# Spectral filter: row loads chunk by chunk behind their stores, column loads of two chunks in two parts

## The chip, the cores and the metric

The kernel runs on the 8 cores of one Trainium2 chip, one image on each. The cores don't exchange data. The time is the device time in microseconds of the slowest core. Three runs of the kernel before gave 534.58, 533.14 and 534.41 us, median 534.41 us.

## The reference

A network of four layers on an image of 96 channels and 56 x 56 pixels for each core. Layers 0 and 1 and the parts before and after stay as they are. What the change touches is the spectral filter of layer 2. In short:

```
t = t + attn2(layernorm(t))     # attn2: 1x1 up to 192 channels, batch norm, relu,
                                #   2-D FFT (56 x 56), relu of (diag * re, diag * im) + bias per channel,
                                #   inverse 2-D FFT, 1x1 down to 96 channels, batch norm
t = t + ffn2(layernorm(t))      # then layer 3: linear attention and a second ffn
```

## The kernel before, in words

All of this is inside one core. `filter_layer` (L1423) does the 2-D transform as two passes of 56-point transforms written as matrix products. The 56 lines of a pass are worked on in 7 chunks (`NC2`) of 8 lines (`NB2`). Between the passes the data are turned through DRAM, since the next pass wants another axis on the partitions.

**First pass.** For each chunk TensorE makes `up` (L1514) and `dft1` (L1527), ScalarE copies the product to `rowf` (L1595), and SyncE stores `rowf` to DRAM: one store of 786 KB for each of chunks 0 to 5 (L1489), three stores of a third each for chunk 6 (L1495).

**Turn.** SyncE waits until every store has landed (L1498). Then it loads the columns (`load_columns`, L1454): chunk 0 in four DMAs, each other chunk in two, one for the real and one for the imaginary part, each into 56 partitions as 8 pieces of 768 bytes. Two buffers `colin` (R = 2) take the chunks in turn, so chunk 2 waits until TensorE has used chunk 0 (L1502). Meanwhile TensorE runs 14 matrix products whose result nobody reads (`stay_warm`, L156, `TURN_WAIT`; each is two records of the profile).

**Second pass.** For each chunk `dft2` (L1544), folding on VectorE, `inv1` (L1558), copy to `images` on ScalarE (L1605), `down` (L1570), copy to `colout` (L1612), and ScalarE issues the store to DRAM (L1615). Only half of the spectrum is kept: 5 frequencies of chunk 0 and 4 of each other chunk.

**Second turn.** ScalarE waits for all seven stores and then issues 16 row loads (`load_rows`, L1464 to L1472): four for chunk 0, two for each other chunk, each into 64 partitions as pieces of 384 bytes. When every engine has issued its last instruction the block ends; semaphores are cleared and all engines meet at a barrier (`clear`, L2124 to L2132). Only then `late_layers` (L1712) begins: TensorE runs 14 more `stay_warm` products, waits for the rows and makes `inv2` (L1782), and VectorE adds its result to `x_cols` (L1939).

The order on each engine is written out by hand. SyncE and ScalarE each have a DMA queue of their own; one instruction of theirs issues one DMA. PSUM banks are handed out in the order of `filter_products` (L1407).

Of the kernel before, what the change touches and what calls it, by code (L numbers as in the profile page):

```python
# [14 lines left out]
B, C, H, W = 8, 96, 56, 56  # L15
CORES = B
T = H * W
# [3 lines left out]
CH = 8 * W  # L21
# [40 lines left out]
HF = 192  # L62
RI = 64
KF = RI + W
NB2 = 8
NC2 = W // NB2
KH = W // 2 + 1
KHP = 32
# [4 lines left out]
KEPT = [len(chunk) for chunk in HALVES]  # L73
FIRST = [sum(KEPT[:n]) for n in range(NC2)]
# [19 lines left out]
WARM_COLS = 320  # L94
IMAGE_WAIT, NORM_WAIT = 2, 1
BAND_WAIT, CENTRE_WAITS, MASK_WAIT = 5, (1, 1, 2, 2), 9
SPREAD_WAIT, TURN_WAIT = 25, 14
PRODUCT_WAIT, MOMENTS_WAIT, VALUE_WAIT = 1, 2, 2


# [55 lines left out]
def stay_warm(nc, s, out, count):  # L156


    for _ in range(count):
        nc.tensor.matmul(out[:, 0:WARM_COLS], s.k["ident"][:, :], s.small_consts[:, 0:WARM_COLS], start=True,  # L160
                         stop=True)
# [1245 lines left out]
def filter_products():  # L1407
    keys = []
    up = [[("up", n, i) for i in range(4)] for n in range(NC2)]
    dft = [[("dft1", n, i) for i in range(3)] for n in range(NC2)]  # L1410
    keys += up[0]
    for n in range(NC2):
        keys += (up[n + 1] if n + 1 < NC2 else []) + dft[n]
    spec = [[("dft2", n, i) for i in range(4)] for n in range(NC2)]
    back = [[("inv1", n, i) for i in range(-(-KEPT[n] // 2))] for n in range(NC2)]
    keys += spec[0]
    for n in range(NC2):
        keys += (spec[n + 1] if n + 1 < NC2 else []) + back[n] + ([("down", n - 1)] if n else [])
    keys += [("down", NC2 - 1)]
    return keys  # L1420


def filter_layer(nc, s):  # L1423
# [6 lines left out]
    with ExitStack() as ctx:  # L1430
# [3 lines left out]
        def sem(name):  # L1434
            return ctx.enter_context(nc.semaphore(name))
# [8 lines left out]
        colout = [sb(f"colout{i}", [128, max(KEPT), C]) for i in range(R)]  # L1444
        mirrored = [sb(f"mirrored{i}", [128, 2, HF]) for i in range(R)]

        gaps_clear, impulse, padded = sem("gaps_clear"), sem("impulse"), sem("padded")
        turn_first = sem("turn_first")
        rowf_stored = [sem(f"rowf_stored{i}") for i in range(R)]
        colin_loaded = [sem(f"colin_loaded{i}") for i in range(R)]  # L1450
        colout_stored = [sem(f"colout_stored{i}") for i in range(R)]
        local = [gaps_clear, impulse, padded, turn_first, *rowf_stored, *colin_loaded, *colout_stored]

        def load_columns(eng, n):  # L1454
            split = NB2 // 2 if n == 0 else NB2
            for a in range(0, NB2, split):
                for part in range(2):
                    dram = s.turn_dram[0]
                    src = bass.AP(dram.tensor, dram.offset + (part * RI + n * NB2 + a) * W * HF,
                                  [(HF, W), (W * HF, split), (1, HF)])  # L1460
                    eng.dma_start(colin[n % R][part * RI:part * RI + W, a:a + split, :], src).then_inc(
                        turn_first if n == 0 and a == 0 else colin_loaded[n % R], 16)

        def load_rows(eng, n):  # L1464
            split = NB2 // 4 if n == 0 else NB2 // 2
            for a in range(0, NB2 // 2, split):
                for part in range(2):
                    dram = s.turn_dram[1]
                    src = bass.AP(dram.tensor, dram.offset + (part * RI + n * NB2 + 2 * a) * KHP * C,
                                  [(C, 2 * KHP), (2 * KHP * C, split), (1, C)])  # L1470
                    eng.dma_start(s.rowin[n][part * RI:(part + 1) * RI, a:a + split, :], src).then_inc(
                        s.rows_first if n == 0 and a == 0 else s.rows_loaded[n], 16)  # L1472

        with nc.Block(no_gpsimd_drain=True) as block:
            @block.gpsimd
            def _(pool):
                for i in range(R):
                    nc.gpsimd.memset(colin[i][:], 0.0).then_inc(gaps_clear, 1)
                pool.wait_ge(gaps_clear, R)

            @block.sync
            def _(sp):
                sp.wait_ge(gaps_clear, R)
                sp.dma_start(s.turn_dram[1][:, KH:KHP, :], colin[0][:, 0:KHP - KH, 0:C]).then_inc(padded, 16)
                for n in range(NC2):
                    if n + 1 < NC2:
                        for i in range(3):
                            moved(sp, ("dft1", n, i))
                        sp.dma_start(s.turn_dram[0][:, n * NB2:(n + 1) * NB2, :],  # L1489
                                     rowf[n % R][:]).then_inc(rowf_stored[n % R], 16)  # L1490
                    else:
                        for i in range(3):
                            moved(sp, ("dft1", n, i))
                            rows = s.turn_dram[0][:, n * NB2:(n + 1) * NB2, :].rearrange("p n h -> p (n h)")
                            sp.dma_start(rows[:, 512 * i:512 * (i + 1)], rowf[n % R][:].rearrange(  # L1495
                                "p n h -> p (n h)")[:, 512 * i:512 * (i + 1)]).then_inc(rowf_stored[n % R], 16)
                for i in range(R):
                    sp.wait_ge(rowf_stored[i], 16 * ((NC2 - i + R - 1) // R + (2 if i == (NC2 - 1) % R else 0)))  # L1498
                sp.wait_ge(padded, 16)
                for n in range(NC2):  # L1500
                    if n >= R:
                        full(sp, ("dft2", n - R, 3))  # L1502
                    load_columns(sp, n)

            @block.tensor
            def _(pe):
# [23 lines left out]
                def dft2(n):  # L1530
                    if n == 0:
                        pe.wait_ge(s.twists_loaded, 16 * len(TWISTS))
                    for i in range(4):
                        key = ("dft2", n, i)
                        take(pe, key)
                        if n == 0 and i == 0:
                            stay_warm(nc, s, ps(key), TURN_WAIT)
                        if n == 0 and i < 2:
                            pe.wait_ge(turn_first, 32)
                        else:  # L1540
                            pe.wait_ge(colin_loaded[n % R], 32 * (n // R + 1))
                        for e in range(2):
                            f = n * NB2 + 2 * i + e
                            last = nc.tensor.matmul(ps(key)[:, e * HF:(e + 1) * HF], k["m2"][:, f * 128:(f + 1) * 128],  # L1544
                                                    colin[n % R][:, 2 * i + e, :], start=True, stop=True)
                        last.then_inc(filled(key), 1)
# [34 lines left out]
                for n in range(NC2):  # L1581
# [3 lines left out]
                    if n:  # L1585
                        down(n - 1)
                down(NC2 - 1)
            @block.scalar
            def _(act):
                for n in range(NC2):  # L1590
# [29 lines left out]
                    if n:  # L1620
                        lowered(n - 1)
                lowered(NC2 - 1)
                for i in range(R):
                    act.wait_ge(colout_stored[i], 16 * ((NC2 - i + R - 1) // R))
                act.wait_ge(padded, 16)
                for n in range(NC2):
                    load_rows(act, n)
            @block.vector
            def _(dve):
                link = chain(dve, s.dve_step)  # L1630
# [81 lines left out]
def late_layers(nc, s, x_out):  # L1712
# [7 lines left out]
    with ExitStack() as ctx:  # L1720
# [12 lines left out]
        hq_pool, hq_act, hq_dve = sem("hq_pool"), sem("hq_act"), sem("hq_dve")  # L1733
        gram, gram_k = sb("gram", [C + 1, C + 1]), sb("gram_k", [C + 1, C])
        kv, kvw, allw = sb("kv", [C, C]), sb("kvw", [C, C]), sb("allw", [C + 1, C])
        local = [act1_ready, lifted, added, hq_pool, hq_act, hq_dve, s.rows_first, *s.rows_loaded]
        on_pool, on_act, on_dve = 0, 1, 2

        xt = {"1": sb("xt_first", [PR, NPR, C]), "2": s.xt}
# [13 lines left out]
        with nc.Block(no_gpsimd_drain=True) as block:  # L1753
# [18 lines left out]
            def _(pe):  # L1772
                def inv2(n):

                    take(pe, ("inv2", n))
                    for e in range(NB2 // 2):
                        if n == 0 and e == 0:
                            stay_warm(nc, s, ps(("inv2", n)), TURN_WAIT)
                            pe.wait_ge(s.rows_first, 32)
                        if e == (NB2 // 4 if n == 0 else 0):  # L1780
                            pe.wait_ge(s.rows_loaded[n], 32)
                        last = nc.tensor.matmul(ps(("inv2", n))[0:C, 2 * e * W:2 * (e + 1) * W], s.rowin[n][:, e, :],  # L1782
                                                k["fi"][:, :], start=True, stop=True)
                    last.then_inc(filled(("inv2", n)), 1)

# [287 lines left out]
def program(nc, x_in, x_out, consts):  # L2073
    s = Shared()
    with ExitStack() as ctx:
# [3 lines left out]
        def sem(name):  # L2079
            return ctx.enter_context(nc.semaphore(name))  # L2080
# [25 lines left out]
        s.xt, s.xq = sb("xt", [PR, NPR, C + 1]), sb("xq", [C, T], F8)  # L2106
        s.x_cols_tile = sb("x_cols", [KP, T])
        s.x_cols = s.x_cols_tile[0:C, :]
        s.rowin = [s.x_cols_tile[:, (n + 1) * CH - NB2 // 2 * C:(n + 1) * CH].rearrange("p (e c) -> p e c", c=C)
                   for n in range(NC2)]  # L2110
        s.rows_first, s.rows_loaded = sem("rows_first"), [sem(f"rows_loaded{i}") for i in range(NC2)]
        s.squares = [sb(f"squares{i}", [PR, 4 * C]) for i in range(2)]
        s.sums, s.std, s.rstd = sb("sums", [PR, NPR]), sb("std", [PR, NPR]), sb("rstd", [PR, NPR])
        with ExitStack() as filter_scope:
# [202 lines left out]
```

## Time and profile before

| what | value |
|---|---|
| median of three runs | 534.41 us |
| the profiled execution | 530.65 us |
| its span, slowest core (core 0) | 528.9 us |
| spans of the eight cores | 521.7 to 528.9 us |
| TensorE busy in the span | 461.6 us (87%) |
| first pass, first `up` to last `dft1` | 329.9 to 369.9 us |
| turn and second pass | 369.9 to 424.3 us |
| second turn, last `down` to first `inv2` | 424.3 to 448.4 us |

All rows are of core 0 of one execution. L numbers are lines of the kernel before. A time on its own is microseconds from the span's start. The product that keeps TensorE warm counts as busy, so the 87% holds time in which nothing is computed.

### The profile page before, as it was taken

The numbers are of one execution on the slowest core, as the hardware profiler recorded it, in microseconds if no ns is written. First come the engines' busy times: TensorE is split into PE (matmuls) and PEld (weight loads), VectorE is DVE, ScalarE is ACT, GpSimd is POOL, SyncE is SP. The second block draws the span as 40 slices with busy tenths as digits, with TensorE's granted clock in tenths as the row PEclk, the third lists the DMA queues.
The fourth block names the chain that finished last, engine by engine and source line by source line (L and its number), as shares of the span: only waits on it lengthen the run. The fifth ranks groups of instructions, "written<-read, shape, count | busy, mean of one in ns | idle before, by whom it ended". The sixth has DMA issues, their size and how long they took to land. (4 is left out here: it accounts for less than half of the span.)

```text
span 528.9 us, 7448 instructions; the slowest of 8 cores (521.7 to 528.9 us)
## 1 busy us (share of the span) xinstructions
PE 461.6 (87%) x2827; PEld 355.6 (67%) x2827; DVE 289.2 (55%) x600; ACT 159.3 (30%) x323; POOL 52.7 (10%) x41
## 2 busy tenths in 40 slices
PE   2899989999999966699998997999799908889983
PEld 1598768768796744345966765866599905758651
DVE  4798799855681553353234227433144200998697
ACT  4420312301201111234511115134022300597395
POOL 7200422000000000015400000100000000120021
PEclk9689998999999989889689898799999957999998
DMA  8800000713064345047950610134775041000002
GB/s 239 282 2 1 0 0 1 199 39 115 1 184 126 103 132 161 0 143 201 294 201 1 146 37 1 40 151 165 183 170 137 30 105 31 2 1 2 0 14 79
DMA packets 34151, 49.19 MB, mean 93 GB/s; under 512 B 6260, under 2 KB 29892, under 8 KB 33284
## 3 DMA queue, kind: packets, MB, share of 16 engines
q1 hardware_dynamic: 29268, 45.92, 30.2%
q10 hardware_dynamic: 4848, 2.80, 1.9%
q8 instruction: 23, 0.38, 0.3%
q14 instruction: 12, 0.10, 0.1%
HBM read 30.39 MB, written 18.32 MB: 92 GB/s over the span
## 5 line engine op out<-in xcount | busy, mean ns | idle before, releaser
L160 PE MATMUL psum<-small_consts 128*128 128x320 f32 x176 | 58.9, 485 | 27.1 <-PEq L2132 17.8
L512 PE MATMUL psum<-stream_high,wconv_high 128*98 128x392 f32 (+1 forms) x248 | 81.5, 328 | 0.0
L512 PE MATMUL psum<-stream_low,wconv_high 128*98 128x392 f32 (+1 forms) x248 | 80.6, 325 | 0.0
L512 PE MATMUL psum<-stream_high,wconv_low 128*98 128x392 f32 (+1 forms) x248 | 80.4, 324 | 0.0
L160 PEld LDWEIGHTS psum<-small_consts 128*128 128x128 f32 x176 | 35.6, 212 | 43.2 <-issue 24.4
L553 PE MATMUL psum<-band,vt 112*32 112x336 f32 (+6 forms) x312 | 40.7, 646 | 7.0 <-DMA band<-image 7.0
L512 PEld LDWEIGHTS psum<-stream_high,wconv_high 128*98 128x98 f32 x248 | 41.7, 168 | 6.0 <-issue 2.2
L512 PEld LDWEIGHTS psum<-stream_high,wconv_low 128*98 128x98 f32 x248 | 41.8, 169 | 4.1
L512 PEld LDWEIGHTS psum<-stream_low,wconv_high 128*98 128x98 f32 x248 | 41.8, 169 | 3.9
L553 PEld LDWEIGHTS psum<-band,vt 112*32 112x32 f32 x312 | 22.2, 131 | 24.7 <-issue 21.7
L757 DVE TENSOR_TENSOR logit<-psum,logit 98x392 f32<-98x392 f32 (+1 forms) x16 | 11.8, 738 | 32.4 <-PE psum L512 32.1
L1767 POOL CAST hq<-act 128x448 fp8e5<-128x448 f16 x14 | 10.1, 724 | 179.7 <-DVE act L1973 149.1
L1637 DVE SCALAR_TENSOR_TENSOR hid<-psum,small_consts 128x384 f32<-128x384 f32 x28 | 15.6, 557 | 20.5 <-PE psum L1514 18.9
L617 ACT ACTIVATE xn<-psum 32x392 f32<-32x392 f32 x24 | 11.7, 489 | 47.2 <-PE psum L553 46.9
L1514 PEld LDWEIGHTS psum<-small_consts,twice 97*128 97x128 f32 x112 | 21.9, 218 | 4.7 <-issue 4.7
L1939 DVE SCALAR_TENSOR_TENSOR x_cols<-psum,small_consts,x 96x448 f32<-96x448 f32 x7 | 7.2, 1041 | 32.5 <-PE psum L1782 32.5
L1514 PE MATMUL psum<-small_consts,twice 97*128 97x192 f32 x112 | 22.7, 365 | 2.0 <-PEq L2132 2.0
L1544 PE MATMUL psum<-colin,m 128*128 128x192 f32 x112 | 19.8, 328 | 2.7 <-DMA colin<-turn 2.7
L1595 ACT ACTIVATE rowf<-psum 128x512 f32<-128x512 f32 x21 | 12.5, 597 | 29.5 <-PE psum L1527 29.5
L1883 ACT ACTIVATE squares<-psum 112x384 f32<-112x384 f32 x21 | 10.5, 498 | 34.2 <-PE psum L1797 33.8
L1544 PEld LDWEIGHTS psum<-colin,m 128*128 128x128 f32 x112 | 18.1, 190 | 3.4 <-issue 3.2
L1650 DVE TENSOR_SCALAR mirrored<-psum,small_consts 128x384 f32<-128x384 f32 (+1 forms) x14 | 8.4, 602 | 21.7 <-PE psum L1544 21.7
(265 smaller groups left out, 819.9 us busy)
## 6 DMA issues: line engine op xcount, KB each, us to landing
band<-image SPq DMA_DIRECT2D x30, 224.0 KB, 3.8
image<-prob SPq DMA_DIRECT2D x12, 392.0 KB, 4.6
turn<-rowf SPq DMA_DIRECT2D x6, 768.0 KB, 3.3
colin<-turn SPq DMA_DIRECT2D x12, 336.0 KB
m<-m_in SPq DMA_DIRECT2D x1, 3584.0 KB, 20.2
band<-image SPq DMA_DIRECT2D x12, 176.0 KB, 3.4
ma<-ma_in SPq DMA_DIRECT2D x1, 1856.0 KB, 24.3
band<-taps_in SPq DMA_DIRECT2D x1, 1372.0 KB, 12.2
```

The lines of the kernel that those rows point to most:

```text
L160: nc.tensor.matmul(out[:, 0:WARM_COLS], s.k["ident"][:, :], s.small_consts[:, 0:WARM_COLS], start=True, stop=True)
L512: last = nc.tensor.matmul(ps(key)[0:2 * TAPS, 0:2 * pairs * QV], wconv[w][:, first:first + 2 * TAPS], rows if pairs == QC else rows[:, :, ...
L553: last = nc.tensor.matmul(ps(("av", h, yb, k))[at:at + HD, (lo - y0) * W:(hi + 1 - y0) * W], vt[:, p, HD * h:HD * h + HD], rhs, start=(i = ...
L617: return nc.scalar.activation(out, in_, ACT.Copy)
L757: nc.vector.tensor_tensor(dst, as_logits(ps(key), r), dst, ALU.add).then_inc(emptied(key), 1)
L1514: last = nc.tensor.matmul(ps(key)[:, e * HF:(e + 1) * HF], w, k["w1f"][0:C + 1, :], start=True, stop=True)
L1544: last = nc.tensor.matmul(ps(key)[:, e * HF:(e + 1) * HF], k["m2"][:, f * 128:(f + 1) * 128], colin[n % R][:, 2 * i + e, :], start=True, s ...
L1595: nc.scalar.activation(rowf[n % R][:].rearrange("p n h -> p (n h)")[:, 512 * i:512 * (i + 1)], ps(("dft1", n, i)), ACT.Copy).then_inc(empt ...
L1637: nc.vector.scalar_tensor_tensor(out=hid[n % R][:, 2 * i:2 * i + 2, :], in0=ps(key)[:, 0:2 * HF].rearrange("p (n h) -> p n h", h=HF), scal ...
L1650: folded = nc.vector.tensor_scalar(other, ps(mirror)[:, o:o + count * HF], 0.0, k["sign"][:, :], ALU.max, ALU.mult)
L1767: nc.gpsimd.tensor_copy(hq[n % 2][:, on_pool, :], act1[n % 2][:, on_pool, :], saturate=False).then_inc(hq_pool, 1)
L1883: nc.scalar.activation(squares[i][n % 2][:, :], ps(("turned" + i, n))[0:PR, 0:4 * C], ACT.Square).then_inc(squared[i], 1)
```

## The change

Four edits in the filter and one where its rows are used.

- **Columns.** Before SyncE stores chunk 5 it waits until the stores of chunks 3 and 4 have landed. Then it loads the first 40 of the 56 lines of chunks 0 and 1 (four DMAs into 40 partitions each). After all stores have landed only the last 16 lines of these two chunks are left to load. Chunk 0 is no longer split in halves. `TURN_WAIT` goes from 14 to 11.
- **Rows.** SyncE issues the row loads, four for each chunk, as soon as that chunk's store has landed; each goes into the 4 partitions (5 for chunk 0) that the chunk's frequencies fill, as 28 pieces of 384 bytes. ScalarE issues only two of the last chunk. They stand behind all column loads in SyncE's order.
- **Padding.** The padding of the row tile is no longer stored to DRAM as zeros and loaded with the rows; GpSimd clears the whole tile `x_cols` (one memset, 128 x 3136) at the start of the filter.
- **Warm products.** Eight follow the last `down` (`REST_WAIT`), and three stand ahead of `inv2` (`ROWS_WAIT`) where 14 stood.
- **Wait for the rows.** One semaphore `rows_moved` counts all 28 loads, and the first `inv2` waits for all of them.

```diff
-SPREAD_WAIT, TURN_WAIT = 25, 14
+SPREAD_WAIT, TURN_WAIT, REST_WAIT, ROWS_WAIT = 25, 11, 8, 3
+AHEAD = 4
...
+        def load_columns(eng, n, w0, w1):
+            for part in range(2):
+                dram = s.turn_dram[0]
+                src = bass.AP(dram.tensor, dram.offset + ((part * RI + n * NB2) * W + w0) * HF,
+                              [(HF, w1 - w0), (W * HF, NB2), (1, HF)])
+                eng.dma_start(colin[n % R][part * RI + w0:part * RI + w1, :, :], src).then_inc(colin_loaded[n % R], 16)
+
+        def load_rows(eng, n, part):
+            dram = s.turn_dram[1]
+            for parity in range(2):
+                src = bass.AP(dram.tensor, dram.offset + ((part * RI + parity) * KHP + FIRST[n]) * C,
+                              [(C, KEPT[n]), (2 * KHP * C, W // 2), (1, C)])
+                at = part * RI + parity * KHP + FIRST[n]
+                eng.dma_start(s.rowin[at:at + KEPT[n], :, :], src).then_inc(s.rows_moved, 16)
...
+                nc.gpsimd.memset(s.x_cols_tile[:, :], 0.0).then_inc(gaps_clear, 1)
...
-                sp.dma_start(s.turn_dram[1][:, KH:KHP, :], colin[0][:, 0:KHP - KH, 0:C]).then_inc(padded, 16)
                 for n in range(NC2):
+                    if n == AHEAD + 1:
+                        sp.wait_ge(rowf_stored[AHEAD % R], 16 * (AHEAD // R + 1))
+                        sp.wait_ge(rowf_stored[(AHEAD - 1) % R], 16 * ((AHEAD - 1) // R + 1))
+                        for early in range(R):
+                            load_columns(sp, early, 0, n * NB2)
...
-                    load_columns(sp, n)
+                    load_columns(sp, n, (AHEAD + 1) * NB2 if n < R else 0, W)
+                sp.wait_ge(gaps_clear, R + 1)
+                for n in range(NC2):
+                    sp.wait_ge(colout_stored[n % R], 16 * (n // R + 1))
+                    load_rows(sp, n, 0)
+                    if n + 1 < NC2:
+                        load_rows(sp, n, 1)
...
                 down(NC2 - 1)
+                take(pe, "rest")
+                stay_warm(nc, s, ps("rest"), REST_WAIT)
...
-                for i in range(R):
-                    act.wait_ge(colout_stored[i], 16 * ((NC2 - i + R - 1) // R))
-                act.wait_ge(padded, 16)
-                for n in range(NC2):
-                    load_rows(act, n)
+                act.wait_ge(gaps_clear, R + 1)
+                act.wait_ge(colout_stored[(NC2 - 1) % R], 16 * ((NC2 - 1) // R + 1))
+                load_rows(act, NC2 - 1, 1)
...
+                    if n == 0:
+                        stay_warm(nc, s, ps(("inv2", n)), ROWS_WAIT)
+                        pe.wait_ge(s.rows_moved, 64 * NC2)
                     for e in range(NB2 // 2):
-                        if n == 0 and e == 0:
-                            stay_warm(nc, s, ps(("inv2", n)), TURN_WAIT)
-                            pe.wait_ge(s.rows_first, 32)
-                        if e == (NB2 // 4 if n == 0 else 0):
-                            pe.wait_ge(s.rows_loaded[n], 32)
...
-        s.rowin = [s.x_cols_tile[:, (n + 1) * CH - NB2 // 2 * C:(n + 1) * CH].rearrange("p (e c) -> p e c", c=C)
-                   for n in range(NC2)]
+        s.rowin = s.x_cols_tile[:, T - W // 2 * C:].rearrange("p (e c) -> p e c", c=C)
```

## Rows read from the trace of the kernel before

**Rows 1.** Page: engine totals (busy, share, instructions) and TensorE's granted clock in 40 slices.

```profile
PE 461.6 (87%) x2827; PEld 355.6 (67%) x2827; DVE 289.2 (55%) x600; ACT 159.3 (30%) x323; POOL 52.7 (10%) x41
...
PEclk9689998999999989889689898799999957999998
```

**Rows 2.** Waits, 370 to 450 us: who waited for whom, us in total, times, longest.

```profile
DVE x_cols L1939 <- PE psum L1782: 32.5, 1, 32.5
...
PE psum L160 <- PEq L2132: 14.4, 1, 14.4
...
PE psum L1544 <- DMA colin<-turn: 2.7, 2, 1.5
```

**Rows 3.** Timeline, 405 to 450 us: start, length, engine, line, operation [idle before].

```profile
420.63 3.71 PE L1570 MATMUL psum<-small_consts,images 96*128 96x96 f32 x32
...
423.12 0.33 ACTq L1615 DMA_DIRECT2D turn<-colout  x1
...
424.90 0.33 ACTq L1615 DMA_DIRECT2D turn<-colout  x1
426.80 10.62 ACTq L1471 DMA_DIRECT2D x_cols<-turn  x16
...
438.76 9.75 PE L160 MATMUL psum<-small_consts 128*128 128x320 f32 x28 [14.42 <-PEq L2132]
...
448.35 1.70 PE L1782 MATMUL psum<-small_consts,x_cols 128*96 128x112 f32 x16
```

**Rows 4.** Timeline, 368 to 406 us.

```profile
368.02 0.32 SPq L1489 DMA_DIRECT2D turn<-rowf  x1
...
369.72 7.70 PE L160 MATMUL psum<-small_consts 128*128 128x320 f32 x28
...
373.51 30.60 SPq L1461 DMA_DIRECT2D colin<-turn  x16
...
377.25 1.46 PE L1544 MATMUL psum<-colin,m 128*128 128x192 f32 x8
...
379.89 1.54 PE L1544 MATMUL psum<-colin,m 128*128 128x192 f32 x8 [1.17 <-DMA colin<-turn]
...
382.93 2.84 PE L1544 MATMUL psum<-colin,m 128*128 128x192 f32 x16 [1.50 <-DMA colin<-turn]
...
385.60 2.35 PE L1558 MATMUL psum<-ma,hid 128*96 128x128 f32 x20
```

**Rows 5.** DMA issues by line: ns to issue one, min/median/max, and first and last start.

```profile
L1461 SPq DMA_DIRECT2D colin<-turn x16: 307/418/460, 373.5 to 403.7; - x16
L1471 ACTq DMA_DIRECT2D x_cols<-turn x16: 622/637/659, 426.8 to 436.8; - x16
L1615 ACTq DMA_DIRECT2D turn<-colout x7: 326/326/350, 395.1 to 424.9; - x7
L1489 SPq DMA_DIRECT2D turn<-rowf x6: 319/320/344, 342.1 to 368.0; - x6
```

**Rows 6.** DMA issues of the page: KB each, median us from issue to landing.

```profile
turn<-rowf SPq DMA_DIRECT2D x6, 768.0 KB, 3.3
...
turn<-colout ACTq DMA_DIRECT2D x6, 192.0 KB, 1.9
x_cols<-turn ACTq DMA_DIRECT2D x12, 96.0 KB, 2.7
```

**Rows 7.** Packets, MB, share of 16 engines: 363.3-366.9, 374.3-382.7, 382.5-387.0, 427.5-439.3 us.

```profile
DMA packets 144, 0.79 MB, mean 218 GB/s; under 512 B 16, under 2 KB 16, under 8 KB 144
...
q1 hardware_dynamic: 1879, 1.38, 78.0%
...
q1 hardware_dynamic: 924, 0.69, 68.7%
...
q10 hardware_dynamic: 3840, 1.38, 50.8%
```

**Rows 8.** Stretches: us, busy PE, PEld, DVE, ACT, POOL, PE's clock, DMA share, GB/s.

```profile
366.90:368.60 1.70, 1.70 (x5) 0.74 (x5) 0.00 (x0) 1.18 (x3) 0.00 (x0) 1.00 0.03 10
368.60:373.20 4.60, 4.60 (x16) 2.87 (x16) 0.00 (x0) 1.39 (x3) 0.00 (x0) 1.00 0.88 342
...
425.00:430.00 5.00, 0.00 (x0) 0.00 (x0) 0.00 (x0) 0.00 (x0) 0.00 (x0) 0.57 0.25 66
...
440.00:445.00 5.00, 5.00 (x15) 3.36 (x14) 0.00 (x0) 0.00 (x0) 0.00 (x0) 0.72 0.01 3
```

More of the change, by code:

```diff
@@ L1418, in filter_products @@
         keys += (spec[n + 1] if n + 1 < NC2 else []) + back[n] + ([("down", n - 1)] if n else [])
-    keys += [("down", NC2 - 1)]
+    keys += [("down", NC2 - 1), "rest"]
     return keys
@@ L1445, in filter_layer @@
         mirrored = [sb(f"mirrored{i}", [128, 2, HF]) for i in range(R)]
-        gaps_clear, impulse, padded = sem("gaps_clear"), sem("impulse"), sem("padded")
-        turn_first = sem("turn_first")
+        gaps_clear, impulse = sem("gaps_clear"), sem("impulse")
         rowf_stored = [sem(f"rowf_stored{i}") for i in range(R)]
@@ L1451, in filter_layer @@
         colout_stored = [sem(f"colout_stored{i}") for i in range(R)]
[L1452 to L1472, printed above, removed]
+        local = [gaps_clear, impulse, *rowf_stored, *colin_loaded, *colout_stored]
+        def load_columns(eng, n, w0, w1):
[11 more added lines that the diff above has]
+                eng.dma_start(s.rowin[at:at + KEPT[n], :, :], src).then_inc(s.rows_moved, 16)
         with nc.Block(no_gpsimd_drain=True) as block:
@@ L1478, in _ @@
                     nc.gpsimd.memset(colin[i][:], 0.0).then_inc(gaps_clear, 1)
-                pool.wait_ge(gaps_clear, R)
+                nc.gpsimd.memset(s.x_cols_tile[:, :], 0.0).then_inc(gaps_clear, 1)
+                pool.wait_ge(gaps_clear, R + 1)
             @block.sync
@@ L1498, in _ @@
                     sp.wait_ge(rowf_stored[i], 16 * ((NC2 - i + R - 1) // R + (2 if i == (NC2 - 1) % R else 0)))
-                sp.wait_ge(padded, 16)
                 for n in range(NC2):
@@ L1537, in dft2 @@
                             stay_warm(nc, s, ps(key), TURN_WAIT)
[L1538 to L1541, printed above, removed]
+                        pe.wait_ge(colin_loaded[n % R], 32 * (n // R + 2))
                         for e in range(2):
@@ L1735, in late_layers @@
         kv, kvw, allw = sb("kv", [C, C]), sb("kvw", [C, C]), sb("allw", [C + 1, C])
-        local = [act1_ready, lifted, added, hq_pool, hq_act, hq_dve, s.rows_first, *s.rows_loaded]
+        local = [act1_ready, lifted, added, hq_pool, hq_act, hq_dve, s.rows_moved]
         on_pool, on_act, on_dve = 0, 1, 2
@@ L1775, in inv2 @@
                     take(pe, ("inv2", n))
+                    if n == 0:
+                        stay_warm(nc, s, ps(("inv2", n)), ROWS_WAIT)
+                        pe.wait_ge(s.rows_moved, 64 * NC2)
                     for e in range(NB2 // 2):
-                        if n == 0 and e == 0:
-                            stay_warm(nc, s, ps(("inv2", n)), TURN_WAIT)
-                            pe.wait_ge(s.rows_first, 32)
-                        if e == (NB2 // 4 if n == 0 else 0):
-                            pe.wait_ge(s.rows_loaded[n], 32)
-                        last = nc.tensor.matmul(ps(("inv2", n))[0:C, 2 * e * W:2 * (e + 1) * W], s.rowin[n][:, e, :],
+                        last = nc.tensor.matmul(ps(("inv2", n))[0:C, 2 * e * W:2 * (e + 1) * W], s.rowin[:, n * NB2 // 2 + e, :],
                                                 k["fi"][:, :], start=True, stop=True)
@@ L2108, in program @@
         s.x_cols = s.x_cols_tile[0:C, :]
-        s.rowin = [s.x_cols_tile[:, (n + 1) * CH - NB2 // 2 * C:(n + 1) * CH].rearrange("p (e c) -> p e c", c=C)
-                   for n in range(NC2)]
-        s.rows_first, s.rows_loaded = sem("rows_first"), [sem(f"rows_loaded{i}") for i in range(NC2)]
+        s.rowin = s.x_cols_tile[:, T - W // 2 * C:].rearrange("p (e c) -> p e c", c=C)
+        s.rows_moved = sem("rows_moved")
         s.squares = [sb(f"squares{i}", [PR, 4 * C]) for i in range(2)]
```

## The prediction

> **What bounds the kernel now.** I read the page first. TensorE is busy 87% of the span, but its clock is down to 5 and 7 tenths in two slices next to each other, the 33rd and 34th of 40 [rows 1]. The view of waits says why: TensorE waits 14.4 us, once, for L2132, the barrier at the filter's end, and VectorE 32.5 us for the first `inv2` [rows 2]. The timeline shows the order [rows 3]. The last `down` ends at 424.34. The last store of `colout` is issued at 424.90, and the first row load at 426.80, so that store had landed. ScalarE then issues 16 row loads until 437.42, and TensorE starts 1.34 us later, at 438.76: the barrier and the clearing. So what holds the block open is ScalarE issuing, not the data. Then come 28 records of `stay_warm` until about 448.3. The reader is to see that two waits stand one behind the other here. Of the 24.0 us from 424.34 to 448.35, TensorE needs none to compute.
>
> The first turn is shorter [rows 4]. The warm products end at about 377.2, `dft2` of chunk 0 starts at 377.25 and stops twice for columns (1.17 and 1.50 us). Chunk 1's `dft2` starts at 382.93 and `inv1` of chunk 0 at 385.60. From there TensorE has work without a gap to 424.34, so a shift at 385.60 goes through to the end. After `inv2` VectorE and TensorE follow a fixed order, so a shift at 448.35 goes through too.
>
> **Row part.** What is removed: 16 issues of 0.637 us on ScalarE behind the last store [rows 5], in all 10.62 us [rows 3], and 11 of 14 warm products. What is added is SyncE's 26 issues and ScalarE's 2. SyncE's stand behind its column loads, the last of which is issued at 403.7 plus one issue time, about 404.2 [rows 5]. Chunks 0 and 1 are stored by then and the others come about every 6 us, so SyncE, which needs at most 4 x 0.64 = 2.6 us for a chunk, is never behind until the last two. The price of one new issue isn't in the trace. The nearest rows are 0.32 us (a store) and 0.64 us (a row load); I take 0.64, the row of the same kind.
>
> Chunk 5's store is issued at 423.12 and lands 1.9 us later [rows 3, 6], at 425.05. SyncE issues its four loads until 427.6, and its two of chunk 6 until 428.9. ScalarE's two run beside it, 426.80 to 428.1. The block now ends at 428.9 where it was 437.42. With the same 1.34 us TensorE starts at 430.25. It makes 6 warm records. At the full clock one takes 7.5/28 = 0.267 us [rows 4], so they end at 431.85. The last load, issued at 428.3, lands 2.7 us later [rows 6], at 431.0, so it is covered. `inv2` starts at 431.85 and not 448.35: **-16.5 us**. With issues of 0.32 the block ends with ScalarE's at 428.1: -17.3.
>
> TensorE's clock is a step of its own. Before, the granted level is 0.57 on average over 425 to 430 [rows 8]. That is 1.00 (2.4 GHz) until 425.7 and 0.50 (1.2 GHz) after, TensorE being idle from 424.34. It is back at 442.8, 4.0 us after TensorE began again (0.72 over 440 to 445). The eight warm products after `down` (16 x 0.267 = 4.3 us) carry TensorE to 428.6, and it starts again at 430.25, so I take it that the level stays. If it falls, half of 4.0 us is lost: +2.0, less what VectorE hides.
>
> Clearing `x_cols` costs GpSimd some 3 us (two memsets of 1536 columns are far from anyone's path), and the padding store goes: I put both at 0. Their cover is 75 us long.
>
> **Column part.** Chunk 4's store is issued 5.2 us before chunk 5's at 368.02 and lands 3.3 us later [rows 4, 6], about 366.1. Four early loads at 0.42 us [rows 5] go out until 367.9, so store 5 isn't held back by issuing. Behind SyncE's new wait stand only stores 5 and 6, whose data aren't ready sooner. But the loads carry 0.98 MB, ahead of 1.57 MB of stores in the same queue. The two stores already keep the DMA engines at 88% with 342 GB/s [rows 8]. Before them is a gap of about 1.8 us (from 367.05, some 0.9 us after the first early issue, to 368.84) that the loads can fill.
>
> How long do the loads take? Nearly all of chunks 0 and 1 (1.38 MB) took 78.0% of 16 engines over 8.4 us [rows 7], which is 7.5 us of the 14 engines that such a load uses (why 14 stands below), or 184 GB/s, so 0.98 MB needs 5.3 us. From below, at the stores' 342 GB/s, it is 2.9 us. From above, at the whole 4.5 us of chunk 2's stretch for 0.69 MB, it is 6.4 us. I take 5.3, from loads of the same pieces. The last store then lands 5.3 - 1.8 = 3.5 us later. Without that, the rest of chunk 0 (two small loads, the second issued at 373.9) would land 2.6 us later at 376.5. With it, `dft2` starts at 380.0. The halt inside chunk 0 and that before chunk 1 are gone, two chunks take 5.6 us, and `inv1` of chunk 0 starts at 385.6, exactly as before: **0.0**. The bounds are -2.4 and +1.1.
>
> Something else is late, though. Eleven warm products end at 369.72 + 22 x 0.267 = 375.6, and TensorE then stands idle for 4.4 us. After 1.4 us of idleness the level fell in rows 8, so I take it to fall here, and to be back after 4.0 us of work: **+2.0 us**.
>
> **Sum.** -16.5 + 0.0 + 2.0 = -14.5 us. The profiled execution, 530.65 us, would take 516.1. The runs' median is 3.8 us above the profiled one, and I take the saving off it: 534.4 - 14.5 = **519.9 us**.
>
> **A rule against it.** The packet counts tell how many engines share a DMA: a store of 128 pieces shows 144 packets, 16 of them tiny, and two column loads of 448 pieces show 924, 14 tiny ones for each [rows 7]. So 128 partitions went over 16 engines and 56 over 14. The Trainium skill (DMA: Bandwidth & Descriptors, "Why a DMA increments its semaphore by 16 and not by 1") says that the largest number up to 16 that divides the slowest dimension of both sides is taken, and that these are the lowest-numbered engines. The trace agrees for 128, 56 and 64 (3840 packets are 3584 pieces and 16 for each of 16 loads). By that rule 40 partitions would go over 10 engines, and 4 over 4.
>
> **Rivals.**
> - **Loads on few engines** (24%). If the number of engines has to divide that of the partitions, as 16 divides 128 and 14 divides 56, then 40 partitions get 10 engines and 4 get 4. The early loads take 5.3 x 14/10 = 7.4 us and `dft2` starts at 382.1: +2.1. A piece of a row takes 0.508 x 16 x 11.8/3840 = 25 ns [rows 7]. The last 8 loads on the same four engines need 8 x 28 x 25 ns = 5.6 us from 426.1, landing about 432.1: +0.3. Time 522.3 us.
> - **Stores not delayed** (22%), if loads and stores share the engines at no cost. Then `dft2` starts at 376.5, 3.5 us earlier, and the idle time of 0.9 us keeps the clock: -2.0 more. Chunk 2's columns may be 0.3 late. Time 514.7 us. Against it stand the busy DMA rows.
> - **Row pieces slow when crowded** (8%). If each takes the 53.5 ns of a column piece (0.687 x 16 x 4.5/924), the last lands at 426.1 + 12.0 + 0.4 = 438.5, and the clock falls as well: 6.65 + 2 us worse, 528.6 us.
> - **Slower than before** (3%). The same crowd on four engines, which with 2.0 us lost to the clock twice decides from a landing at 444.35 on: 426.1 + 224t + 0.4 gives t = 80 ns. At 120 ns the rows land at 453.4: about 543 us. A row piece at 25 ns speaks against it.
> - **The loads don't run behind their stores** (3%): SyncE gets to them only after 426.8, say because a wait is for all. 26 issues of 0.64 end at 443.4, and `inv2` starts at 446.4: -2 + 2, and 2 more with the clock at half, time 536.4. Its place in SyncE's order speaks against it.
>
> **How the numbers follow.** My forecast has 40%. The range 513.5 to 527 holds it, the first two rivals and the unknown issue price: 86%. Its own range is 517 to 522. A difference under 0.3% can't be told from none. Faster 0.94, same 0.02 (between the third and fourth rival), slower 0.04.
>
> **What would show it.** `inv2` starts at about 432 plus the shift of the columns; the gap of TensorE at the barrier is near 1.6 us and not 14.4. Last store of `rowf` landing near 377 and not 373.5; a fall of the clock between 376 and 384. SyncE's row loads in seven groups from 404 on. It is wrong if the last store lands on time (then better), if the row loads land after 434, or if the clock is at half in `inv2`.

## The result: 6 us faster, not 14.5

The changed kernel takes 528.0 us (median of four runs, 526.6 to 528.8) where the one before takes 534.0 (four runs): ratio 0.987, 95% interval 0.984 to 0.990. Forecast were 519.9 us, with a range of 513.5 to 527.0, which ends below the result. So the sign was right and the size less than half.

The stretch ahead of the filter takes a different time in every execution: the filter's first `up` starts anywhere from 323.6 to 336.3 us on the cores of these traces. I therefore compare stretches inside each core and give the median over the eight cores. T is the end of the last `dft1`.

| us, median of 8 cores | before | changed | forecast | difference |
|---|---|---|---|---|
| T to SyncE's first column load after the stores (the last store has landed) | 3.5 | 9.0 | 7.0 | +5.5 |
| T to `dft2` of chunk 0 | 7.6 | 12.5 | 10.1 | +5.0 |
| T to `inv1` of chunk 0 | 16.0 | 20.4 | 17.7 | +4.4 |
| T to the end of the last `down` | 55.0 | 60.8 | 57.0 | +5.8 |
| issue of the last `colout` store to its landing | 1.9 | 5.2 | 1.9 | +3.3 |
| last `down` to the first `inv2` | 24.0 | 11.6 | 7.5 | -12.4 |
| first `inv2` to the end | 80.6 | 81.6 | 80.6 | +1.0 |

The parts add up to +5.8 - 12.4 + 1.0 = -5.6 us, against the 6.0 us of the timed runs.

**The profile after.** The wait at the barrier [rows 2] has shrunk from 14.4 to 3.9 us, and TensorE's wait for columns has grown from 2.7 to 6.6. These are the changed kernel's waits, 365 to 450 us:

```profile
DVE x_cols L1942 <- PE psum L1785: 20.2, 1, 20.2
...
PE psum L1547 <- DMA colin<-turn: 6.6, 2, 5.5
...
PE psum L161 <- PEq L2134: 3.9, 1, 3.9
```

Its timeline of the first turn answers to [rows 4]:

```profile
371.17 2.67 SPq L1459 DMA_DIRECT2D colin<-turn  x4
...
373.95 0.34 SPq L1490 DMA_DIRECT2D turn<-rowf  x1
...
374.34 3.28 SPq L1496 DMA_DIRECT2D turn<-rowf  x3
...
374.79 6.08 PE L161 MATMUL psum<-small_consts 128*128 128x320 f32 x22
...
382.88 12.52 SPq L1459 DMA_DIRECT2D colin<-turn  x8
...
386.39 8.17 PE L1547 MATMUL psum<-colin,m 128*128 128x192 f32 x32 [5.52 <-DMA colin<-turn]
...
394.40 2.35 PE L1561 MATMUL psum<-ma,hid 128*96 128x128 f32 x20
```

The four early loads take 2.67 us to issue, not 1.7. The stores that follow them land late, and SyncE issues its next load 6.7 us after the last store's issue (376.21), where it was 3.0. The 32 records of `dft2` take 8.17 us; at full speed two chunks take 5.6. The granted clock (last but two column) tells why:

```profile
375.00:380.00 5.00, 5.00 (x20) 3.51 (x19) 0.00 (x0) 0.59 (x1) 0.00 (x0) 1.00 0.97 312
380.00:385.00 5.00, 0.88 (x4) 0.29 (x2) 0.00 (x0) 0.00 (x0) 0.00 (x0) 1.00 0.41 140
385.00:390.00 5.00, 3.61 (x11) 3.61 (x12) 0.56 (x1) 0.00 (x0) 0.00 (x0) 0.51 0.22 35
390.00:395.00 5.00, 5.00 (x28) 5.00 (x28) 3.52 (x7) 0.00 (x0) 0.00 (x0) 0.81 0.33 79
```

After 5.5 us of idleness TensorE works at the half level (1.2 GHz) in 385 to 390. The packets of 371 to 383 us and the landing times of the DMAs issued in it:

```profile
DMA packets 1897, 2.57 MB, mean 214 GB/s; under 512 B 104, under 2 KB 1384, under 8 KB 1896
...
turn<-rowf SPq DMA_DIRECT2D x1, 768.0 KB, 7.0
turn<-rowf SPq DMA_DIRECT2D x3, 256.0 KB, 6.7
```

Of the 104 tiny packets 64 belong to the four stores (16 each, as in [rows 7]). That leaves 40 for four early loads: 10 engines each. A store landed after 3.3 us before [rows 6], and now after 7.

The second turn, answering to [rows 3]:

```profile
430.73 3.71 PE L1573 MATMUL psum<-small_consts,images 96*128 96x96 f32 x32
...
435.00 0.33 ACTq L1621 DMA_DIRECT2D turn<-colout  x1
440.40 0.79 ACTq L1467 DMA_DIRECT2D x_cols<-turn  x2
...
442.69 3.13 PE L161 MATMUL psum<-small_consts 128*128 128x320 f32 x6 [3.91 <-PEq L2134]
...
445.65 2.19 PE L1785 MATMUL psum<-small_consts,x_cols 128*96 128x112 f32 x16
```

ScalarE waits from the last store's issue at 435.00 to 440.40 for it to land, 5.4 us where it was 1.9. The six warm records that follow take 3.13 us, half speed again.

Behind the warm records TensorE then still waits for the rows, on six of the eight cores. Core 2 waits longest, 2.91 us:

```profile
434.15 3.35 PE L161 MATMUL psum<-small_consts 128*128 128x320 f32 x6 [4.73 <-PEq L2134]
440.42 1.85 PE L1785 MATMUL psum<-small_consts,x_cols 128*96 128x112 f32 x9 [2.91 <-DMA x_cols<-turn]
```

The last row piece ends 10.3 to 14.3 us after the last `down` (median 10.9, from the packets' times), and on every core `inv2` starts 0.6 to 1.0 us behind it. The forecast had the rows in after 6.7 us.

### The profile page after: what moved, and what is told of

Read it like the earlier page. It is cut to its first block and busy times, and to the rows that moved or that the text cites. A ratio compares the mean times of both kernels' runs of the same rounds, so it can differ in the third digit from the quotient of the medians.

```text
span 527.0 us, 7438 instructions; the slowest of 8 cores (518.7 to 527.0 us)
## 1 busy us (share of the span) xinstructions
PE 466.1 (88%) x2815; PEld 357.5 (68%) x2815; DVE 289.3 (55%) x600; ACT 159.2 (30%) x323; POOL 55.3 (10%) x42
## 5 line engine op out<-in xcount | busy, mean ns | idle before, releaser
L513 PE MATMUL psum<-stream_high,wconv_high 128*98 128x392 f32 (+1 forms) x248 | 81.3, 328 | 0.0
L161 PE MATMUL psum<-small_consts 128*128 128x320 f32 x164 | 57.4, 499 | 17.7 <-DMA small_consts<-small_in 10.4
L161 PEld LDWEIGHTS psum<-small_consts 128*128 128x128 f32 x164 | 33.8, 217 | 33.8 <-issue 14.9
L554 PEld LDWEIGHTS psum<-band,vt 112*32 112x32 f32 x312 | 22.4, 132 | 24.2 <-issue 20.4
L1547 PE MATMUL psum<-colin,m 128*128 128x192 f32 x112 | 22.2, 359 | 6.6 <-DMA colin<-turn 6.6
L1772 POOL CAST hq<-act 128x448 fp8e5<-128x448 f16 x14 | 10.1, 723 | 168.5 <-DVE act L1976 137.9
L1642 DVE SCALAR_TENSOR_TENSOR hid<-psum,small_consts 128x384 f32<-128x384 f32 x28 | 15.6, 558 | 19.3 <-PE psum L1520 17.7
L618 ACT ACTIVATE xn<-psum 32x392 f32<-32x392 f32 x24 | 11.8, 491 | 46.7 <-PE psum L554 46.4
L1547 PEld LDWEIGHTS psum<-colin,m 128*128 128x128 f32 x112 | 20.8, 213 | 7.3 <-DMA colin<-turn 6.0
L1520 PEld LDWEIGHTS psum<-small_consts,twice 97*128 97x128 f32 x112 | 20.6, 208 | 4.7 <-issue 4.7
L1520 PE MATMUL psum<-small_consts,twice 97*128 97x192 f32 x112 | 21.5, 350 | 2.0 <-PEq L2134 2.0
L1601 ACT ACTIVATE rowf<-psum 128x512 f32<-128x512 f32 x21 | 12.5, 597 | 28.2 <-PE psum L1533 28.2
L1611 ACT ACTIVATE images<-psum 96x512 f32<-96x512 f32 (+1 forms) x15 | 8.6, 579 | 38.5 <-PE psum L1561 38.5
L1911 ACT ACTIVATE sum<-psum 128x448 f16<-128x448 f32 x42 | 19.6, 545 | 0.0
## 6 DMA issues: line engine op xcount, KB each, us to landing
band<-taps_in SPq DMA_DIRECT2D x1, 1372.0 KB, 13.1
```

Of the source, the lines that this page charges most:

```text
L513: last = nc.tensor.matmul(ps(key)[0:2 * TAPS, 0:2 * pairs * QV], wconv[w][:, first:first + 2 * TAPS], rows if pairs == QC else rows[:, :, ...
L554: last = nc.tensor.matmul(ps(("av", h, yb, k))[at:at + HD, (lo - y0) * W:(hi + 1 - y0) * W], vt[:, p, HD * h:HD * h + HD], rhs, start=(i = ...
L618: return nc.scalar.activation(out, in_, ACT.Copy)
L1520: last = nc.tensor.matmul(ps(key)[:, e * HF:(e + 1) * HF], w, k["w1f"][0:C + 1, :], start=True, stop=True)
L1601: nc.scalar.activation(rowf[n % R][:].rearrange("p n h -> p (n h)")[:, 512 * i:512 * (i + 1)], ps(("dft1", n, i)), ACT.Copy).then_inc(empt ...
L1642: nc.vector.scalar_tensor_tensor(out=hid[n % R][:, 2 * i:2 * i + 2, :], in0=ps(key)[:, 0:2 * HF].rearrange("p (n h) -> p n h", h=HF), scal ...
```

## The experiments

All times of a row below belong together: timed median, ratio to the kernel before (timed beside it) with its interval, and medians over the cores of the trace.

| kernel | us | ratio | T to last `down` | last `down` to `inv2` | after |
|---|---|---|---|---|---|
| before | 534.0 | | 55.0 | 24.0 | 80.6 |
| changed | 528.0 | 0.987 (0.984-0.990) | 60.8 | 11.6 | 81.6 |
| rows alone | 523.2 | 0.978 (0.970-0.986) | 55.5 | 12.4 | 81.3 |
| columns alone | 538.7 | 1.010 (1.006-1.013) | 60.8 | 23.9 | 80.6 |
| rows merged | 529.2 | 0.991 (0.988-0.994) | 60.8 | 13.1 | 81.5 |
| 22 warm products | 527.3 | 0.989 (0.981-0.997) | 58.1 | 11.6 | 81.5 |
| 32 lines, a chunk sooner | 519.7 | 0.973 (0.968-0.978) | 53.2 | 12.3 | 81.7 |
| rows in three groups | 518.6 | 0.969 (0.963-0.975) | 54.9 | 10.2 | 81.5 |
| 32 lines, same place | 525.0 | 0.981 (0.976-0.987) | 57.8 | 11.9 | 81.4 |
| both mended | 516.7 | 0.969 (0.964-0.974) | 53.3 | 10.6 | 80.6 |
| last three held | 526.6 | 0.988 (0.984-0.993) | 55.0 | 14.6 | 81.3 |

### Each part alone

```diff
 # rows alone: the changed kernel, columns as before (chunk 0 in halves again)
-SPREAD_WAIT, TURN_WAIT, REST_WAIT, ROWS_WAIT = 25, 11, 8, 3
+SPREAD_WAIT, TURN_WAIT, REST_WAIT, ROWS_WAIT = 25, 14, 8, 3
...
-                        for early in range(R):
-                            load_columns(sp, early, 0, n * NB2)
...
 # columns alone: the kernel before
-SPREAD_WAIT, TURN_WAIT = 25, 14
+SPREAD_WAIT, TURN_WAIT, ROWS_WAIT = 25, 11, 14
...
+                        for early in range(R):
+                            load_columns(sp, early, 0, n * NB2)
...
```

Expected of the rows alone: 

> The changed kernel with the column loads of the kernel before (no early loads, chunk 0 in halves, 14 warm products at the first turn); the row loads stay behind their stores. Theory (the two parts act on their own): in the medians over the eight cores of the two traces the first inv2 starts 11.6 us after the last down and not 24.0 us, and what follows it takes 1.0 us more, so this kernel gains 11.4 us on the kernel before, 522.6 us if that is 534.0, and is 5.4 us faster than the change. TensorE reaches the end of the last down 55.0 us after the last dft1 and not 60.8 us. Rival (the row loads on SyncE also hold up the column phase): the last down stays later than 57 us after the last dft1, and the time is 525 us or more.

Expected of the columns alone: 

> The kernel before with only the column edit: first 40 lines of chunks 0 and 1 loaded ahead of chunk 5's store, 11 warm products at the first turn; the row loads and the padding as before, with 14 warm products ahead of inv2. Theory (the early loads stand ahead of the last stores in the same queue): the last store lands 8.9 us after the last dft1 and not 3.5 us, the last down ends at 60.8 us and not 55.0 us, and the kernel is slower than before by 5.8 us, 539.8 us if that is 534.0. Rival (the column loss comes from the row loads): no change, 534 us.

Both came as the theory said: 523.2 (522.6 expected) and 538.7 (539.8). So the row part gains about 11 us and the column part loses about 5. The column loss is all there without the new row loads, and the late landing of the last store is all there without the early column loads: 4.7 us in the rows alone, 1.9 in the columns alone. Timeline of the rows alone:

```profile
424.13 0.33 ACTq L1621 DMA_DIRECT2D turn<-colout  x1
429.47 0.80 ACTq L1470 DMA_DIRECT2D x_cols<-turn  x2
431.80 2.42 PE L161 MATMUL psum<-small_consts 128*128 128x320 f32 x6 [3.90 <-PEq L2134]
```

### What the clock costs in the column part

```diff
-SPREAD_WAIT, TURN_WAIT, REST_WAIT, ROWS_WAIT = 25, 11, 8, 3
+SPREAD_WAIT, TURN_WAIT, REST_WAIT, ROWS_WAIT = 25, 22, 8, 3
```

> The changed kernel with 22 warm products at the first turn instead of 11, which carry TensorE from the last dft1 to where the columns land, some 11.6 us later. Theory (part of the column loss is TensorE's clock, which falls in the idle time): dft2 of chunk 0 starts at the same place, at the full level instead of the half one, and the kernel gains 1 to 2 us, 526.5 us. Rival (the clock costs nothing here because chunk 2's columns then arrive late instead): the last down ends where it did, 60.8 us after the last dft1, and the time is 528 us.

`dft2` of chunk 0 starts at the same place (12.3 us after T), and its two chunks take 5.47 us:

```profile
368.14 12.01 PE L161 MATMUL psum<-small_consts 128*128 128x320 f32 x44
...
380.62 5.47 PE L1547 MATMUL psum<-colin,m 128*128 128x192 f32 x32 [0.48 <-DMA colin<-turn]
```

`inv1` comes 2.8 us sooner, the last `down` 2.7 us. The timed gain, 0.7 us, is smaller than its interval can tell, so the size rests on the traces. The rival is out: chunk 2's columns are late in both kernels and don't eat the gain.

### Bytes or engines ahead of the last stores

```diff
 # 32 lines, same place
-AHEAD = 4
+AHEAD, EARLY = 4, 32
...
-                            load_columns(sp, early, 0, n * NB2)
+                            load_columns(sp, early, 0, EARLY)
...
-                    load_columns(sp, n, (AHEAD + 1) * NB2 if n < R else 0, W)
+                    load_columns(sp, n, EARLY if n < R else 0, W)
...
 # 32 lines, a chunk sooner
-AHEAD = 4
+AHEAD = 3
```

Expected at the same place: 

> The changed kernel with 32 instead of 40 lines loaded early, at the same place (ahead of chunk 5's store); the other 24 lines follow after all stores. Theory (40 partitions go over 10 engines, 32 over 16, so an engine has 64 pieces of 768 bytes ahead of the stores and not 128): the last store lands about 6 us after the last dft1 and not 9.0, and the time is 2 to 3 us under that of the change, 525.5 us. Rival (it is the bytes, a fifth less): the last store lands at 8 us or later, and the time is within 1 us of the change, 527.5 us.

Expected a chunk sooner: 

> The changed kernel with the early loads one chunk sooner: 32 lines of chunks 0 and 1 ahead of chunk 4's store instead of 40 ahead of chunk 5's. Theory (early loads cost what they keep the last stores waiting; the earlier ones hold up store 4 only, and 32 partitions go over 16 DMA engines where 40 went over 10): the last store lands 3.5 to 5 us after the last dft1 and not 9.0 us, dft2 starts at about 7.5 us and not 12.5, the last down ends at about 54 us, and the time is 6 us under that of the change, 522 us. Rival (any early load costs as much wherever it stands, since the same DMA work has to be done before the columns are complete): the last store lands later than 7 us and the time is 527 us or more.

At the same place SyncE's first load after the stores comes 6.1 us after T and not 9.0, with a fifth fewer bytes: bytes alone would give some 7.9 (5.5 x 0.8 + 3.5). The packets of 364 to 375 us of this kernel count the engines:

```profile
DMA packets 1665, 2.38 MB, mean 216 GB/s; under 512 B 128, under 2 KB 1152, under 8 KB 1664
```

128 less the stores' 64 is 64: 16 engines for each load into 32 partitions. The time came as the theory said, 525.0 us (525.5 expected).

A chunk sooner, the last stores aren't held up at all: 3.5 us, as before. Both chunks are complete at once, and the last `down` comes 1.8 us sooner than in the kernel before. This is the early load that pays: 519.7 us (522 expected). Its timeline:

```profile
355.32 1.81 SPq L1459 DMA_DIRECT2D colin<-turn  x4
...
363.58 1.77 SPq L1496 DMA_DIRECT2D turn<-rowf  x3
364.12 6.08 PE L161 MATMUL psum<-small_consts 128*128 128x320 f32 x22
367.84 16.59 SPq L1459 DMA_DIRECT2D colin<-turn  x10
371.53 5.47 PE L1547 MATMUL psum<-colin,m 128*128 128x192 f32 x32 [1.33 <-DMA colin<-turn]
```

### Row loads ahead of the last stores

```diff
 # rows merged (columns as in the changed kernel)
+        groups = ((0, 0), (1, 4), (5, 6))
...
 # rows in three groups (columns as before)
+        groups = ((0, 0), (1, 3), (4, 6))
...
 # both: one DMA over the partitions of chunks a to b, behind the stores of the last two of them
-                for n in range(NC2):
-                    sp.wait_ge(colout_stored[n % R], 16 * (n // R + 1))
-                    load_rows(sp, n, 0)
+                for a, b in groups:
+                    stored(sp, a, b)
+                    load_rows(sp, a, b, 0)
...
 # last three held (seven groups, columns as before)
-                    sp.wait_ge(colout_stored[n % R], 16 * (n // R + 1))
+                    for m in ((n,) if n < 4 else (5, 6)):
+                        sp.wait_ge(colout_stored[m % R], 16 * (m // R + 1))
```

Expected of the merged rows: 

> The changed kernel with its row loads in three groups of chunks instead of seven: chunk 0, chunks 1 to 4 in one (16 partitions) and chunks 5 and 6 in one (8 partitions), 12 DMAs and not 28, the same pieces. Theory (a load into 4 partitions goes over 4 DMA engines, these are the same four for all, and the last stores queue up behind the row loads there): the last store lands 1.9 us after its issue and not 5.3 us, the first inv2 starts about 7.0 us after the last down and not 11.6 us, and the time is 4.6 us under that of the change, 523.4 us. Rival (the crowd is one of bytes or pieces, or the time is set by SyncE's issuing and the barrier): the last store still lands 4 us or more after its issue, and the time is 527 to 528 us.

This failed: 529.2 us and not 523.4. The last store landed 6.5 us after its issue, later than in the changed kernel, which is the rival's sign. But it doesn't decide between them, for the edit had put 1792 pieces (chunks 1 to 4) on the engines when chunk 4's store had landed, just ahead of the last two stores. The next two kernels keep the engines free there.

Expected of the three groups: 

> Columns as in the kernel before (14 warm products), row loads in three groups: chunk 0, chunks 1 to 3 (12 partitions), chunks 4 to 6 (12 partitions), so that none is under way when the last two stores are issued. Theory (row pieces still queued hold up the last stores): the last store lands 1.9 us after its issue, ScalarE and SyncE have issued the last loads 3.8 us after the last down (7.0 in the kernel with the rows alone), and the pieces, 1344 of them at the 300 to 400 each us that the run with merged groups showed, are in about 8 us after the last down, against 12.4 with the rows alone: 4 us faster than the rows alone, 519 us. Rival (what counts is how many pieces come after the last store, and 1344 are three times as many as 448): the first inv2 starts 12 us or more after the last down, and the time is 523 us or more.

Expected of the last three held: 

> The kernel with the rows alone (columns as before, seven groups, each load into 4 partitions), but the row loads of chunks 4 and 5 wait, like chunk 6's, until the last store has landed. So none is under way when the last stores are issued, as in the run with three groups, but the 1344 pieces go over 4 engines instead of 12. Theory (both matter: row loads under way hold up the stores, and 4 engines move a piece each 25 ns or so): the last store lands 1.9 us after its issue as with three groups, and the first inv2 starts 2.5 + 1 + 8.4 + 0.4 = 12.3 us after the last down, against 10.2 with three groups and 12.4 with the rows alone; time 523 us. Rival (the number of engines doesn't matter): inv2 at 10.2 us, time 518.5 us as with three groups.

In both the last store lands 2.0 us after its issue. Three groups, core 0:

```profile
424.60 0.33 ACTq L1628 DMA_DIRECT2D turn<-colout  x1
426.55 0.75 SPq L1473 DMA_DIRECT2D x_cols<-turn  x2
426.59 0.93 ACTq L1473 DMA_DIRECT2D x_cols<-turn  x2
...
433.90 2.61 PE L1792 MATMUL psum<-small_consts,x_cols 128*96 128x112 f32 x16 [3.00 <-DMA x_cols<-turn]
```

Last three held:

```profile
426.38 7.11 SPq L1470 DMA_DIRECT2D x_cols<-turn  x10
426.39 0.84 ACTq L1470 DMA_DIRECT2D x_cols<-turn  x2
...
438.34 1.83 PE L1786 MATMUL psum<-small_consts,x_cols 128*96 128x112 f32 x16
```

Three groups took 518.6 us (519 expected) and the last three held 526.6 (523 expected). Against the rows alone, three groups gain 4.6 us in the timed medians but 2.5 in the stretches of the table.

So row loads under way hold up the last store. With three groups they still hold up chunk 4's store, which here takes 5.7 us to land. ScalarE waits for it before it copies chunk 6 into the same `colout` buffer, and so issues the last store 1.5 us after the last `down` and not 0.6:

```profile
424.08 0.49 ACT L1625 ACTIVATE colout<-psum 128x384 f32<-128x384 f32 x1 [2.32 <-DMA turn<-colout]
```

What remains behind the last store is the same 1344 pieces in both, and they show the engines. These are the packets after the last store, first of three groups (426.3 to 433), then of last three held (426.2 to 438):

```profile
DMA packets 1393, 0.52 MB, mean 78 GB/s; under 512 B 1392, under 2 KB 1392, under 8 KB 1392
...
q10 hardware_dynamic: 696, 0.26, 33.7%
q1 hardware_dynamic: 696, 0.26, 29.5%
```

```profile
DMA packets 1393, 0.52 MB, mean 44 GB/s; under 512 B 1392, under 2 KB 1392, under 8 KB 1392
...
q1 hardware_dynamic: 1160, 0.43, 17.3%
q10 hardware_dynamic: 232, 0.09, 3.1%
```

1392 is 1344 + 48: 4 loads on 12 engines, or 12 loads on 4. The twelve loads together take 20.4% of 16 engines' time, near the quarter that four engines make, so I take it that they share the same four. On core 0 a packet takes 0.632 x 16 x 6.7/1392 = 49 ns on twelve engines and 0.204 x 16 x 11.8/1392 = 28 ns on four (37 to 50 and 28 to 34 on the eight cores). From the first piece to the last it is 4.5 us on twelve and 10.1 on four, in the median over the cores: three times the engines is worth a factor of 2.2 here, not of 3.

`inv2` starts 14.6 us after the last `down` on four engines, 4.4 later than on twelve, and the last piece ends 13.5 us after it against 8.9. My theory had said 12.3 for `inv2`. It had the pieces too fast, and it missed SyncE's issuing: ten issues took 7.11 us, up to 1.76 us for one, as below. They held the barrier until 11.2 us after the last `down`, and six warm records at half speed followed.

### Both mended

```diff
-SPREAD_WAIT, TURN_WAIT, REST_WAIT, ROWS_WAIT = 25, 11, 8, 3
-AHEAD = 4
+SPREAD_WAIT, TURN_WAIT, REST_WAIT, ROWS_WAIT = 25, 12, 10, 7
+AHEAD = 3
...
+        groups = ((0, 0), (1, 3), (4, 6))
...
```

> The two mended parts together: 32 lines of chunks 0 and 1 loaded ahead of chunk 4's store, 12 warm products at the first turn; row loads in three groups (chunk 0, 1 to 3, 4 to 6); 10 warm products after the last down and 7 ahead of inv2, so that TensorE's clock stays. Theory (the two savings add): from the last dft1 to the last down 53.2 us, from there to the first inv2 10.2 us, what follows 80.6 us instead of 81.5 as in the kernel before, in all 16.8 us faster than before, 517 us. Rival (the savings don't add, as the column loads then crowd the row loads): 519 us or more.

516.7 us came out: 17 us under the kernel before, 11 under the change. The savings add, from T to `inv2` 63.8 us where it was 79.3. The ten and seven warm products bring what follows `inv2` back to 80.6, so the +1.0 of the changed kernel was TensorE's clock: its granted level is 1.00 in the two microseconds in which `inv2` starts here, and was 0.50 in the changed kernel.

The agreement with 517 is in part luck. The expectation took 81.5 us as what follows `inv2` in the kernel before, where it is 80.6, and so counted 0.9 us too many. The stretches give 15.5 us; the other 1 to 2 us of the timed gain aren't in them, and the interval (14 to 19 us) covers both.

On six of the eight cores `inv2` now starts 10.55 us after the last `down`, right behind the warm products, while the last row piece is in after 8.9 us (median). So TensorE's own warm products set that time there, and the 10.6 doesn't show how soon the rows could be used.

## Why the prediction was wrong

**What bounds the kernel, right.** ScalarE's sixteen issues held the block open. The barrier wait went from 14.4 to 3.9 us, and the row part alone gained about 11 us.

**Row part, two steps failed.** The first is that the last store lands 1.9 us after its issue, at 426.80 as before. I took the 1.9 from a kernel in which nothing else used the DMA engines then. I reckoned that SyncE's row loads never fall behind in *issuing*, which was so for the last groups, and didn't ask whether their *data* do. They did: a group of 448 pieces on four engines needs 448/4 x 25 ns = 2.8 us, the last groups come 3.5 and 1.8 us apart, and the stores share those four engines. The landing took 5.2 us: +3.3. One issue without a backlog costs 0.35 us and not the 0.64 that I took, which gave 1.0 back. So TensorE restarted 8.2 us after the last `down`, forecast 5.9.

The second is "so it is covered". The last rows were to be in 6.7 us after the last `down` and came after 10.9: 3.3 us of it by the late store, most of the rest because the last loads took 3.9 us from issue to their last piece (core 0) and not 2.7. `inv2` follows them on every core. From the restart to `inv2` it was 3.4 us and not 1.6, and warm products at full speed would have given little of that back, as the rows weren't there. That is 11.6 us where the sum had 7.5.

**The clock at the second turn, wrong side.** I took the level to stay. The idle time before the barrier grew to 3.9 us with the late landing, and the level fell. The six warm records took 3.13 us and not 1.6, which hid behind the rows on most cores, and what follows `inv2` took 1.0 us more.

**Column part, the mis-sized term is the early loads' 5.3 us.** The mechanism was right: the loads stand ahead of the last stores, the stores land late, TensorE idles and the clock falls. But the delay of the stores was 5.5 us where the sum had 3.5. The rival with ten engines had 5.6, and 10 engines is what the packets show. The rule of the Trainium skill (DMA: Bandwidth & Descriptors, "Why a DMA increments its semaphore by 16 and not by 1"), by which a DMA takes the largest number of engines up to 16 that divides the slowest dimension of both sides, was the better guide here: the packet counts agree for 40, 32, 12 and 4 partitions. The clock cost 2.7 us and not 2.0 (22 warm products). Chunk 2's columns were late (by 1.07 us on core 0), which I had priced only in a rival: from `inv1` of chunk 0 to the last `down` it is 40.2 us and was 38.7. In all +5.8 where I had +2.0.

**Rivals.** "Loads on few engines" named the right cause for both parts. It priced the stores' delay rightly (5.6 us, measured 5.5) but the rows at 0.3 us, where `inv2` came 4.1 later than forecast: it counted the pieces behind the last store and not those ahead of it. Its time of 522.3 us is still 5.7 below the result.

## What to carry to other kernels

A transfer moved off the critical path isn't free of it: ask which transfers on the path will queue behind it, on the same DMA engines, even when they come from another queue. A store that lands late also keeps its buffer, and what waits for that buffer is late too. Before making a DMA smaller and earlier, look at how many engines it will use; many small loads into 4 partitions keep 4 engines busy and hold up every store that needs all 16. When a wait that has been covered by warm products moves, move their number with it, for the idle time costs a second time through the clock.

## What the runs showed of the hardware

- Issuing a DMA isn't of fixed price. A row load costs 0.35 us on an idle queue, and up to 1.87 us in the changed kernel where earlier loads were still queued; an early column load 0.39 or 1.43 us. All row and column issues of the changed kernel, min/median/max in ns:

```profile
L1467 SPq DMA_DIRECT2D x_cols<-turn x26: 242/353/1867, 414.3 to 440.6; - x26
L1459 SPq DMA_DIRECT2D colin<-turn x18: 307/417/1427, 371.2 to 413.8; - x18
```

- Stores that ScalarE issues wait behind loads that SyncE issued: two queues, the same engines (1.9 us to landing alone, 5.2 us beside the loads).
- A 384-byte piece takes 28 ns when 4 engines work and 49 ns when 12 do (core 0), and 1344 of them take 10.1 us on 4 and 4.5 us on 12 (median of 8 cores). What they share isn't settled by these runs.
